# One group of half-array products in a slot, and the experts' products in one run

## The chip, the cores and the metric

The kernel runs on one core of one Trainium2 chip. The time is device microseconds (us) of one execution. It is the median of a few runs, and one more execution was recorded by the hardware profiler.

## The reference

Input x is (8, 512, 128) in float32: 8 batches of 512 tokens. Four blocks follow one another, each with a residual and a layer norm ahead of and behind it.

```
x = x + LN(attention(LN(x)))   # 16 heads of 8, distance bias -|i-j| * 0.5**h, softmax
x = x + LN(lora_ffn(LN(x)))    # base product + 8 gated rank-8 products
x = x + LN(wkv(LN(x)))         # LN inside; scans over 512 steps; sigmoid(r) * num/den @ Wo.T
x = x + LN(moe(LN(x)))         # 8 experts 128 -> 512 -> 128, relu, the top 2 of 8 weigh the sum
```

The attention's scores and all experts' products are most of the arithmetic. A batch needs the four blocks in order, and batches are independent.

## The kernel before, in words

All engines run one written-out order of steps, `PLAN` (`make_plan`, L77). Every step has a due time in *slots*, the list is sorted by it, and each engine issues its own share of the steps in that order; nothing is reordered when the kernel runs, and an engine that waits in one step holds everything behind it. A batch takes up 16 slots of attention (`SLOTS_OF_BATCH`), and its later steps (`CHAIN`, L64: the LoRA block, WKV, the gate) lie over the attention slots of the next two batches. Its experts begin at slot 40 from its base (`MOE_AT`), two units of `UNITS_E` a slot. So from slot 40 to slot 127 every slot holds attention for one batch, experts for another and some chain steps of a third, and the work repeats every 16 slots. Slots 0 to 39 have no experts; slots 128 to 133 have only the second half of the attention, and after them only chain and experts are left.

One slot of attention is four `event` steps (e = 0 to 3). In each, TensorE issues two products that use half of the array's rows each (L725): one of q and k for a head's row maxima, into one of two PSUM banks (`BANK_MAX[u % 2]`), and one for the exponentials of another head, six slots later in the pipeline (`LAG`), into one of two other banks (`BANK_EXP[v % 2]`). The two of a pair lie in different halves of the array. VectorE reads the first bank with a fused add and max (L930), ScalarE the second with an exp (L599), and GpSimd multiplies the diagonal block of that result by a table (L498). A pair must find both its banks read, so pair e = 2 waits for the readers of pair 0, and pair 3 for those of pair 1:

```
pe.wait_ge(S["s1_used"], n - 1)    # L735: VectorE has read unit n - 2
pe.wait_ge(S["exp_done"], n - 1)   # L751: ScalarE has read unit n - 2
```

`weigh` (L760) multiplies the four results of the slot before by the values: four float32 products of 9 columns each that share the array by columns. It waits for GpSimd's four multiplications (`near_done`).

An expert unit is `expert_up` (L809), which fills the one bank `BANK_Z` and waits until ScalarE has read the unit before; `hidden` (L643), ScalarE's relu of it; and `expert_down` (L820), which adds into `BANK_Y`. Both products are float32 over the whole array.

The chain steps on TensorE (transposes and projections) share one bank, `BANK_MISC`: each waits until the result of the step before has been copied out (`misc_free`). On VectorE they are `norm_stats` (L900), `normalize` (L909, which waits for an inverse root from GpSimd) and the elementwise steps of WKV, among them two scans and a reciprocal of 512 elements (L1026). In VectorE's queue they stand between the events of L930.

The slot before, on TensorE: up, [chain at .1], pair 0, pair 1, down of the unit before, [chain at .4], up, [chain at .6], pair 2, pair 3, weigh, down, [chain at .9]. On VectorE: pairs 0 and 1, chain steps of .4 to .6, pairs 2 and 3, chain steps of .9 to the next slot's .15.

Of the kernel before, what the change touches and what calls it, by code (L numbers as in the profile page):

```python
# [55 lines left out]
LAG = 6  # L56
# [20 lines left out]
def make_plan():  # L77

    steps = []

    def add(at, name, b, arg=None):
        steps.append((at, len(steps), name, b, arg))

    add(-30.0, "first_loads", 0)
    add(-29.0, "constants", 0)
    add(-6.0, "weights", 0)
    add(12.8, "tables", 0)
    for e in range(EXPERTS):
        add(12.9 + 0.25 * e, "fold", 0, e)
    for k, name in enumerate(("fold_gate", "b1_rows", "bias_out")):  # L90
        add(14.9 + 0.1 * k, name, 0)
    for b in range(BATCH):
        base = SLOTS_OF_BATCH * b
        for at, name in PREPARE + CHAIN:
            add(base + at, name, b)
        for k in range(STACK_DMAS):
            add(base + STACKS_AT + STACKS_EVERY * k, "stack", b, k)
        for g in range(GROUPS):
            add(base + HG * g + 4.19, "max_t", b, g)
            add(base + HG * g + LAG + 4.92, "head_out", b, g)  # L100
            add(base + HG * g + LAG + 5.4, "head_t", b, g)
        for s in range(STEPS):
            add(base + LAG + 1 + s + 0.8, "weigh", b, s)
        for e in range(EXPERTS):
            add(base + max(MOE_AT - 1.5, MOE_AT + 2 * e - 5.0), "share_row", b, e)
            add(base + MOE_AT + 2 * e - 1.3, "x_share", b, e)
        for n in range(UNITS_E):
            odd, at = n % 2, base + MOE_AT + n // 2
            add(at + (0.5 if odd else 0.0), "expert_up", b, n)
            add(at + (0.55 if odd else 0.05), "hidden", b, n)  # L110
            add(at + (1.3 if odd else 0.85), "expert_down", b, n)
    for s in range(SLOTS_OF_BATCH * BATCH + LAG):
        for e in range(HG):
            add(s + (0.2 if e < 2 else 0.7), "event", s, e)
    return [step[2:] for step in sorted(steps)]


PLAN = make_plan()


# [1031 lines left out]
```

## Time and profile before

| What | Value |
|---|---|
| Time, median of 3 runs | 1124.79 us (1124.12 to 1125.26) |
| The profiled execution | 1122.0 us, of it 1120.2 us span |
| TensorE (PE) busy | 970.6 us, 87% of the span |
| VectorE (DVE) busy | 671.3 us, 60% |
| ScalarE (ACT) busy | 537.3 us, 48% |
| GpSimd (POOL) busy | 495.1 us, 44% |
| Mean granted TensorE clock | 0.969 |

Shares are means over the span. TensorE is near its limit only from slot 40 on (from 276 us). Slot s of the text is found in the timeline by its pairs: slot 60 starts at 421.76 us, slot 76 at 539.19 us. A float32 product appears as two records of the same shape, and "x2" or "x8" is a run of records, whose starts tell more than their ends.

### The profile page before, as it was taken

The page shows a single profiled execution, that of the slowest core. Times are in us where ns is not written, and L with a number is a line of the kernel's source. Part 1 is how long each engine was busy: PE and PEld are TensorE (multiplying, and loading weights), DVE is VectorE, ACT ScalarE, POOL GpSimd, SP SyncE. Part 2 cuts the span into 40 slices and gives each one's busy share as a digit, 9 for nine tenths or more (in the row PEclk, how much of TensorE's full clock was granted, in tenths as well). Part 3 has the DMA queues.
Part 4 walks back from the last instruction along what each step waited for, and adds up shares of the span by engine and source line. Part 5 has one row for each costly group of instructions (what it writes and reads, how often), then busy time and mean ns, then how long its engine had stood idle before and what let it go on. Part 6 is the DMA issues. An engine that isn't in the chain of part 4 may idle for free.

```text
span 1120.2 us, 13593 instructions
## 1 busy us (share of the span) xinstructions
PE 970.6 (87%) x4053; PEld 344.2 (31%) x4053; DVE 671.3 (60%) x2179; ACT 537.3 (48%) x1005; POOL 495.1 (44%) x831
## 2 busy tenths in 40 slices
PE   2148777668999999999999999999999999888996
PEld 1011123122433333333333332333333333333332
DVE  2247567786678586777677768766776663335100
ACT  3016574444555555564546555655555555332332
POOL 3014354543555455456545544644554455332211
PEclk9999998776999999999999999999999999999999
DMA  3563022002301330024001410141001100200200
GB/s 75 77 191 58 11 59 37 10 20 69 55 29 27 71 65 29 15 66 82 30 10 44 94 45 10 39 90 43 20 1 39 39 20 1 66 19 0 66 20 10
DMA packets 40920, 49.14 MB, mean 44 GB/s; under 512 B 8333, under 2 KB 28998, under 8 KB 39302
## 3 DMA queue, kind: packets, MB, share of 16 engines
q1 hardware_dynamic: 35708, 43.54, 16.8%
q10 hardware_dynamic: 5138, 4.73, 1.5%
q8 instruction: 33, 0.54, 0.2%
q14 instruction: 41, 0.34, 0.1%
HBM read 39.18 MB, written 8.52 MB: 43 GB/s over the span
## 4 chain that ended last, share of the span: by engine, by line
PE 60%; DVE 19%; POOL 6%; issue 5%; DMA 3%; SPq 3%; ACT 2%; ACTq 2%; POOLq 0%; DVEq 0%
PE ps L675 56%; DVE biased L930 5%; PE ps L686 3%; SPq L382 2%; ACTq L545 2%; DVE normed_b L916 1%; DMA k_stack<-qk_parts_dram 1%; DVE mixed L1005 1%; DVE normed_d L916 1%; POOL qk_parts L483 1%; DVE normed_co L916 1%; DMA x_row<-shares 1%; PE ps L776 1%; POOL x_res L472 1%; DVE normed_a L916 1%
## 5 line engine op out<-in xcount | busy, mean ns | idle before, releaser
L930 DVE CUSTOM_DVE_ANT_0 biased<-ps,band 128x512 bf16<-128x512 f32 x512 | 330.8, 683 | 191.1 <-PE ps L675 189.9
L498 POOL TENSOR_TENSOR probs<-probs,near 128x128 f32<-128x128 f32 x512 | 237.7, 475 | 323.9 <-ACT probs L599 318.5
L599 ACT ACTIVATE probs<-ps 128x512 f32<-128x512 f32 x512 | 279.2, 598 | 64.5 <-PE ps L675 63.4
L649 ACT ACTIVATE hidden<-ps 128x512 f32<-128x512 f32 x256 | 152.9, 597 | 288.9 <-PE ps L675 288.8
L675 PE MATMUL ps<-hidden,w 128*128 128x512 f32 x512 | 282.7, 634 | 0.0
L675 PE MATMUL ps<-x_share,w 128*128 128x512 f32 x512 | 269.1, 607 | 1.4 <-POOL x_share L513 1.4
L675 PE MATMUL ps<-k_stack,q_stack 60*128 60x512 bf16 x512 | 173.3, 411 | 57.8 <-DVE maxima L930 28.9
L675 PE MATMUL ps<-q_stack,k_stack 62*128 62x512 bf16 x512 | 165.1, 400 | 3.5 <-DMA q_stack<-max_parts 2.7
L675 PE MATMUL ps<-probs,v_aug 128*9 128x512 f32 x1024 | 144.1, 637 | 4.6 <-POOL probs L498 4.6
L675 PEld LDWEIGHTS ps<-hidden,w 128*128 128x128 f32 x512 | 81.8, 189 | 150.8 <-issue 95.0
L513 POOL TENSOR_TENSOR x_share<-x_row,h_t_d 128x512 f32<-128x512 f32 x64 | 83.0, 1297 | 101.0 <-DMA x_row<-shares 53.6
L675 PEld LDWEIGHTS ps<-x_share,w 128*128 128x128 f32 x512 | 87.1, 191 | 92.9 <-issue 66.1
L675 PEld LDWEIGHTS ps<-k_stack,q_stack 60*128 60x128 bf16 x512 | 32.9, 95 | 225.1 <-issue 121.1
L902 DVE BATCH_NORM_STATS2 stats_do<-normed_do 128x6 f32<-128x128 f32 x32 | 6.9, 279 | 69.5 <-ACT normed_do L533 69.5
L940 DVE TENSOR_SCALAR max_parts<-ps 16x128 bf16<-16x128 f32 x32 | 8.8, 277 | 60.6 <-PE ps L758 60.2
L930 DVE DVE_READ_ACCUMULATOR2_ANT maxima<- 128x1 f32 x512 | 41.4, 81 | 0.0
L675 PEld LDWEIGHTS ps<-q_stack,k_stack 62*128 62x128 bf16 x512 | 31.1, 94 | 15.3 <-issue 6.8
L675 PEld LDWEIGHTS ps<-probs,v_aug 128*9 128x9 f32 x1024 | 15.3, 89 | 56.3 <-issue 44.5
L477 POOL TENSOR_TENSOR qk<-qk,qk_parts 128x512 f32<-128x512 f32 x16 | 18.3, 1159 | 29.5 <-ACT qk_parts L570 26.1
L1026 DVE RECIPROCAL den<-den 128x512 f32<-128x512 f32 x8 | 26.8, 3353 | 0.3
L776 PE MATMUL ps<-ident,heads_t 128*128 128x128 f32 x128 | 19.7, 276 | 4.2 <-ACT heads_t L607 4.2
L675 PE MATMUL ps<-h_t_a,wq 128*128 128x512 f32 x16 | 11.9, 831 | 12.5 <-ACT h_t_a L533 11.7
(194 smaller groups left out, 934.0 us busy)
## 6 DMA issues: line engine op xcount, KB each, us to landing
x_row<-shares SPq DMA_DIRECT2D x64, 256.0 KB, 3.8
qk_parts_dram<-qk_parts SPq DMA_DIRECT2D x96, 64.0 KB
q_stack<-qk_parts_dram SPq DMA_DIRECT2D x96, 64.0 KB
k_stack<-qk_parts_dram SPq DMA_DIRECT2D x16, 192.0 KB
x_in<-in_x SPq DMA_DIRECT2D x8, 256.0 KB, 4.0
k_stack<-qk_parts_dram SPq DMA_DIRECT2D x16, 128.0 KB
w<-in_w ACTq DMA_DIRECT2D x1, 2048.0 KB
q_stack<-max_parts SPq DMA_DIRECT2D x128, 2.0 KB
```

The lines of the kernel that those rows point to most:

```text
L382: sp.dma_start(in_rows[i][half, part].rearrange("d h n -> h d n"), qk_parts[i][HALF * half:HALF * half + HALF, part, :]).then_inc(S["parts ...
L498: pool.tensor_tensor(block_, block_, near[:, head(g, r), :], ALU.mult).then_inc(S["near_done"], 1)
L513: pool.tensor_tensor(x_share[:, n % 2, :], x_row[:, n % ROW_RING, :], h_t_d[:, b % 2, :], ALU.mult).then_inc(S["x_share_s"], 1)
L545: act.dma_start(dst, src).then_inc(S["loaded"], 16)
L599: act.activation(probs[:, step % 2, r, :], ps[:, BANK_EXP[v % 2], :], ACT.Exp, scale=SLOPES[head(step // NT, r)]).then_inc(S["exp_done"], 1)
L649: act.activation(hidden[:, n % 2, :], ps[:, BANK_Z, :], ACT.Relu).then_inc(S["hidden_s"], 1)
L675: return pe.matmul(out, lhs, rhs, start=start, stop=stop, skip_group_check=True, **kw)
L686: last = pe.transpose(misc[:, i * P:(i + 1) * P], src(i), ident[:])
L776: last = pe.transpose(misc[:, i * P:(i + 1) * P], heads_t[:, i * P:(i + 1) * P], ident[:])
L916: last = dve.tensor_scalar(normed[n][:, i, :], src[:, i, :], moments[n][:, i, 0:1], scale[:, i:i + 1], ALU.subtract, ALU.mult)
L930: dve.tensor_tensor_reduce(biased[:, u % 2, :], ps[:, BANK_MAX[u % 2], :], band[:, (NT - 1 - i) * P:(NT - 1 - i) * P + SEQ], 1.0, LOWEST, ...
L1026: dve.reciprocal(den[:], den[:]).then_inc(S["winv_s"], 1)
```

## The change

Only due times in `make_plan` change; no step is added or removed and no engine's code is touched.

```
         for s in range(STEPS):
-            add(base + LAG + 1 + s + 0.8, "weigh", b, s)
+            add(base + LAG + 1 + s + 0.21, "weigh", b, s)
...
-            add(at + (0.5 if odd else 0.0), "expert_up", b, n)
-            add(at + (0.55 if odd else 0.05), "hidden", b, n)
-            add(at + (1.3 if odd else 0.85), "expert_down", b, n)
+            add(at + (0.3 if odd else 0.0), "expert_up", b, n)
+            add(at + (0.31 if odd else 0.01), "hidden", b, n)
+            add(at + (1.05 if odd else 0.45), "expert_down", b, n)
     for s in range(SLOTS_OF_BATCH * BATCH + LAG):
         for e in range(HG):
-            add(s + (0.2 if e < 2 else 0.7), "event", s, e)
+            add(s + (0.2 if e < 2 else 0.22), "event", s, e)
```

The slot after it, on TensorE: up, down of the unit before, [chain at .1], pair 0, pair 1, weigh, pair 2, pair 3, up, [chain at .4], down, [chain at .6 and .9]. On VectorE: pairs 0 to 3 in a row, then all chain steps of the slot in a row, up to the next slot's .15. ScalarE and GpSimd have their four event steps in a row too, and the chain steps behind them. SyncE's steps keep their order.

## Rows read from the trace of the kernel before

**Rows 1.** Page, part 4: the chain that ended last, by engine.
```profile
PE 60%; DVE 19%; POOL 6%; issue 5%; DMA 3%; SPq 3%; ACT 2%; ACTq 2%; POOLq 0%; DVEq 0%
```
**Rows 2.** Windows: length, then busy of PE, PEld, DVE, ACT, POOL, granted clock, DMA.
```profile
168.20:276.20 108.00, 78.03 (x373) 24.61 (x372) 77.98 (x258) 48.00 (x89) 49.47 (x92) 0.75 0.15 35
...
421.80:539.20 117.40, 113.44 (x506) 40.81 (x506) 83.84 (x270) 64.88 (x123) 61.30 (x102) 1.00 0.20 46
...
950.00:1120.20 170.20, 148.39 (x386) 60.35 (x386) 42.35 (x144) 52.12 (x90) 42.26 (x48) 0.97 0.10 30
```
**Rows 3.** Timeline, TensorE in slot 61: start us, us, engine, line, operation, records.
```profile
429.43 0.39 PE L675 MATMUL ps<-k_stack,q_stack 60*128 60x512 bf16 x1
...
429.97 1.12 PE L675 MATMUL ps<-hidden,w 128*128 128x512 f32 x2
...
431.88 0.39 PE L675 MATMUL ps<-k_stack,q_stack 60*128 60x512 bf16 x1
...
432.42 1.05 PE L675 MATMUL ps<-probs,v_aug 128*9 128x512 f32 x8
...
433.40 1.13 PE L675 MATMUL ps<-hidden,w 128*128 128x512 f32 x2
...
435.32 0.39 PE L675 MATMUL ps<-k_stack,q_stack 60*128 60x512 bf16 x1
```
**Rows 4.** Timeline, TensorE where whole-array products follow one another.
```profile
955.92 1.02 PE L675 MATMUL ps<-x_share,w 128*128 128x512 f32 x2
956.78 1.02 PE L675 MATMUL ps<-hidden,w 128*128 128x512 f32 x2
```
**Rows 5.** Timeline, the readers of slot 61's pairs 0 and 1.
```profile
429.86 0.69 DVE L930 CUSTOM_DVE_ANT_0 biased<-ps,band 128x512 bf16<-128x512 f32 x1 [0.92 <-PE ps L675]
...
430.09 1.08 ACT L599 ACTIVATE probs<-ps 128x512 f32<-128x512 f32 x2
...
431.08 0.08 DVE L930 DVE_READ_ACCUMULATOR2_ANT maxima<- 128x1 f32 x1
```
**Rows 6.** Timeline, slot 66: a pair that waited for its bank.
```profile
466.62 0.08 DVE L930 DVE_READ_ACCUMULATOR2_ANT maxima<- 128x1 f32 x1
...
466.76 0.39 PE L675 MATMUL ps<-k_stack,q_stack 60*128 60x512 bf16 x1
```
**Rows 7.** Timeline, from `wkv_t` to `wkv_k`, slots 63 and 64.
```profile
444.06 0.63 PE L686 MATMUL ps<-ident,normed_c 128*128 128x128 f32 x4
...
446.68 0.93 DVE L1005 SCALAR_TENSOR_TENSOR mixed<-delta,mix_k,xs_t 128x512 f32<-128x512 f32 x1 [0.31 <-POOL delta L506]
...
447.96 1.02 PE L675 MATMUL ps<-mixed,wkk 128*128 128x512 f32 x2
```
**Rows 8.** Timeline, `q_mm` and its copy, slot 66.
```profile
469.85 1.13 PE L675 MATMUL ps<-h_t_a,wq 128*128 128x512 f32 x2
...
471.09 0.78 ACT L533 ACTIVATE qk<-ps,bq_scaled,q_scale 128x512 f32<-128x512 f32 x1 [0.44 <-PE ps L675]
```
**Rows 9.** Timeline, `norm_d` and `moe_t`, slot 68.
```profile
484.40 2.54 DVE L916 TENSOR_SCALAR normed_d<-x_res,moments_d,rstd_d 128x128 f32<-128x128 f32 x4 [0.87 <-POOL rstd_d L454]
...
487.00 0.65 PE L686 MATMUL ps<-ident,normed_d 128*128 128x128 f32 x4 [0.28 <-DVE normed_d L916]
```
**Rows 10.** Groups by form of VectorE from 421.7 to 538.9 us: busy, mean ns, idle before.
```profile
L1026 DVE RECIPROCAL den<-den 128x512 f32<-128x512 f32 x1 | 3.4, 3352 | 0.0
...
L916 DVE TENSOR_SCALAR normed_b<-x_attn,moments_b,rstd_b 128x128 f32<-128x128 f32 x4 | 2.5, 674 | 0.0
...
L916 DVE TENSOR_SCALAR normed_bo<-normed_bo,moments_bo,rstd_bo 128x128 f32<-128x128 f32 x4 | 1.2, 372 | 0.0
...
L902 DVE BATCH_NORM_STATS2 stats_bo<-normed_bo 128x6 f32<-128x128 f32 x4 | 0.9, 278 | 0.0
...
L906 DVE BATCH_NORM_AGGREGATE moments_bo<-stats_bo 128x2 f32<-128x6 f32 x4 | 0.4, 156 | 0.0
```
**Rows 11.** The same of GpSimd.
```profile
L472 POOL TENSOR_TENSOR x_res<-x_attn,normed_bo 128x512 f32<-128x512 f32 x1 | 1.3, 1281 | 0.7 <-DVE normed_bo L916 0.7
...
L454 POOL TENSOR_TENSOR rstd_bo<-var_eps_bo,minus_half 128x4 f32<-128x4 f32 x1 | 1.0, 1018 | 0.1
```

## The prediction

> **What bounds the kernel now.** I read the page's chain first: TensorE carries 60% of it, VectorE 19% [rows 1]. The windows say where. One full period of 16 slots (slots 60 to 75) takes 117.4 us, with TensorE busy 113.4 of them at full clock and VectorE 83.8; in slots 24 to 39, ahead of the experts, TensorE has only 78.0 of 108.0 us and a clock of 0.75, and VectorE is as busy as it is [rows 2]. So from slot 40 on the order is packed: 4.0 us of TensorE idle in 117.4. Whatever the change saves there must come out of the products' own spacing, and whatever wait it adds shows at once.
>
> **What the change saves.** I take the spacing of starts in slot 61, which has no chain step on TensorE [rows 3]: pairs 0 and 1 0.54, two whole-array products 1.91, pairs 2 and 3 0.54, weigh 0.98, two whole-array products 1.92: 5.89 us. Where whole-array products follow one another, each takes 0.86 [rows 4]. So a whole-array product costs 0.10 more when it is the first behind pairs or weigh, and about 0.10 more when pairs follow it. Before, all four of a slot pay one of these; after, only the first and the last of the run of four: 4 x 0.86 + 2 x 0.10 = 3.64 for 3.83, so 0.2 us less in a slot. Chain steps inside the run are whole-array as well and don't break it. Slots 40 to 133 have both kinds: 94 x 0.2 = 19 us. Weigh followed by pairs doesn't occur before. Its nearest rows are weigh followed by a whole-array product, 0.98, and the four streams without any switch, 0.86; I take 0.98 and keep 0.86 and 1.08 as ends (12 us less, 10 us more over those slots).
>
> The Trainium skill, TensorEngine Tiling (Array Packing), section Tiling Modes, says that changing the tiling mode drains the engine, while a change of tile does not. Counted so, a slot goes from five changes to four, one drain of the 0.1 kind less: 10 us in all. The rows give twice that, since the first weight load behind a change is exposed too; I keep the rows' 19.
>
> **What the new group costs by itself.** Call the start of pair 0 zero. VectorE starts on it at 0.43 and has read pairs 0 and 1 at 1.73; ScalarE's two exps run from 0.66 to 1.74 [rows 5]. A waiting pair starts 0.06 behind the end of the read [rows 6]. After the change pair 2 is due at 0.54 + 0.98 = 1.52 (pair 0 was read at about 1.15, no wait), and pair 3 at 1.74, but may start at 1.80: 0.06 us a slot, 1.0 in a period. Before, pair 2 came at 2.45 [rows 3], so VectorE could come to pair 0 more than 1 us late for nothing. Now every tenth that VectorE is late at pair 0 delays pair 3, and TensorE with it, by the same tenth. That is the heart of my forecast.
>
> The same Tiling page, section Performance Considerations, says that tiling speeds up TensorE but not the reading of PSUM. By the average it does no harm here (four reads of 0.65 are 2.6 us in a slot of 7.3); by place it decides, since all four pairs now come within 1.8 us.
>
> **How late VectorE is.** It has read pair 3 at about 3.25 plus its own lateness. The next pair 0 wants it at 5.74 + 0.43 + T (the slot's chain work on TensorE) plus the same lateness. So 2.9 us + T are left for all chain work of the slot, waits included, and nothing lies between its steps any more. Norms with aggregation take 1.3 (0.9 + 0.4), normalizing 1.2 alone and up to 2.5 beside GpSimd, the long reciprocal 3.35 [rows 10]; GpSimd's add takes 1.3 and its inverse root 1.0, about 1.3 with the step ahead of it [rows 11]. Walking through the period:
> - slot 61: `norm_bo` 1.25, GpSimd's add 1.4, `stats_c` 1.3 = 3.95, T = 0: late by 1.05 in slot 62; from there 0.2 in slot 63.
> - slot 64: mix, stats, product, scan, mix, normalize, scan: behind by 1.3 in slot 65; its reciprocal with the products around it (4.7) makes 1.3 again in slot 66.
> - slot 67: `norm_co` 1.85, GpSimd's add, `stats_d`, `max_parts`: 1.6 in slot 68.
> - slot 72: bias and stats, root on GpSimd, `norm_ao`: 0.5 in slot 73. There `stats_do`, `stats_b`, both normalizations (6.5 in all): 2.4 in slot 74.
> - `max_parts` ahead of pair 0 in three more slots: 0.2 each.
> Together 9.0 us. It is an estimate by these rows; were all normalizations 1.2, it would be about 5.
>
> **Chain steps on TensorE that lose their cover.** Steps due at .4 or .6 and .9 of a slot had pairs, weigh and whole-array products between them, and have one or none now.
> - `wkv_k`: 446.68 + 0.93 - 444.06 = 3.55, 3.6 from `wkv_t` with the release [rows 7]; between them now only the transposes (0.44), up and down (1.72): waits 1.4, not 0. `wkv_v` 0.2, and `wkv_r`, whose mix stands behind product and scan, 1.4.
> - `k_mm` stands right behind `q_mm`, whose copy ends at 471.09 + 0.78 - 469.85 = 2.02 [rows 8]: 2.08 for 0.86, waits 1.2.
> - `moe_t`: `norm_d` takes 2.54 [rows 9] and starts at 3.25 + 1.6; TensorE is there after up and down at 5.5: waits 1.9, for 0.28 before.
> - `outer_t` waits for `head_norm` behind `outer`: 0.8; the first down of a batch waits for `expert_sum` behind the exps: 0.4; `max_t` for the copy of `wkv_k`: 0.9, as now.
> Together 8.2 us.
>
> **The sum.** Idle in a period after: 1.0 + 9.0 + 8.2 = 18.2. Before it is 4.0 by the windows [rows 2]; since the ends of products are modelled, the starts say nearer 5. The waits that go (0.5 of weigh in slot 71, 0.9 of `lora_t`) are in those. So 18.2 - 5.0 - 16 x 0.2 = +10 us in 117.4. Slots 40 to 127 are 5.5 periods: +55, less 3 since the last period has no q and k of a next batch: +52. Slots 128 to 133 save 1.
> Slots 7 to 39: VectorE is the bound [rows 2]. Weigh moves ahead of pair 2 and waits for GpSimd's multiplications of the pair 3 just before, some 0.3 us a slot in slots without chain; chain waits as above in slots 24 to 39. I put +8, between 0 and +20.
> Slots 134 on: up and down alternate as before, and the tail is 170 us [rows 2]; only the spacing of chain steps becomes uneven: +1, between -3 and +6.
> All: +52 - 1 + 8 + 1 = +60. The profiled execution is 1122.0 us, so 1182; the median of the runs stands 2.8 above it: 1185.
>
> No edit touches SyncE's order or the DMAs; x rows for the experts are loaded a slot or more ahead, and `x_share` stands behind all four events on GpSimd, which removes one wait there (slot 71) and adds none that I find.
>
> **The rivals.**
> 1. *The switches win.* VectorE and the chain catch up in the longer run of whole-array products (3.6 us), the lateness stays near zero, and only pair 3's 0.06 is paid: -19 + 6 = -13, with weigh's ends -25 to -3: about 1112. For it: VectorE is busy only 71% of the period [rows 2]. Against it: the waits of `k_mm`, `wkv_k` and `moe_t` hang on nothing but adjacency, and are 4.2 us a period against 2.2 saved.
> 2. *Half the lateness.* Only the adjacency waits are paid in full, and VectorE is late by some 4 us a period: 13.2 - 8.2 = +5 us a period, 28 + 7 = +35: about 1160. For it: normalizing falls to 1.2 when GpSimd is idle [rows 10].
> 3. *The clock.* In slots 24 to 39, where TensorE is busy 72%, the granted clock is 0.75 of full, so part of the stretch ran at 1.2 for 2.4 GHz [rows 2]. After the change it has waits of 1.4 to 2.4 us in five slots of 16, between dense work. If one or two of these cost a stretch at half clock each period, some 2 to 4 us a period come on top: +11 to +22, about 1200. Against it: slot 66 has such a wait today, and the period's clock is full.
> 4. *No change*: the terms cancel, 1124.8 within 0.2%. It would need savings three times those of the rows, or half of them and hardly any wait.
>
> **How the numbers follow.** My case 0.60, rival 1 0.09, rival 2 0.16, rival 3 0.13, rival 4 0.02. The likeliest gives 1185, its own range 1165 to 1205 (lateness 5 to 12 a period, the early slots 0 to 20, weigh's ends). Taking in most of rivals 2 and 3: 1145 to 1210. What a measurement of this kernel can tell from no change is about 0.2%, 2.2 us. Faster 0.09, same 0.02, slower 0.89.
>
> **What would show it.** Right: in a period of 16 slots about 127 us for 117.4; TensorE busy 110 to 111 us of it; whole-array products 0.86 apart in their run; pair 3 most often 0.3 behind pair 2; TensorE's waits for VectorE's maxima over 8 us a period for 6 to 8 slots, and waits of over 1 us at `k_mm`, `wkv_k`, `wkv_r` and `moe_t`. Wrong: a period below 120 us, VectorE on pair 0 within 0.5 us in all slots, or a third of the loss outside slots 40 to 127.

## The result: 82 us slower, and the profile after

The changed kernel takes 1206.38 us (median of 4 runs, 1203.73 to 1209.77) against 1124.45 us of the kernel before in the same comparison: a ratio of 1.0729, 95% interval 1.0705 to 1.0754. The profiled execution is the slowest of the four, 1209.8 us with a span of 1208.0 us. It stands beside a profiled execution of before of 1122.0 us, so the two traces differ by 88 us, 6 more than the medians. In what follows "5.96 us for 5.88" means 5.96 where the kernel before (or, where it is said, the forecast) has 5.88.

The page of the kernel after, its chain by engine and its clock row:

```profile
PE 50%; DVE 29%; POOL 6%; issue 4%; ACT 4%; DMA 3%; SPq 3%; ACTq 2%; POOLq 0%; DVEq 0%
...
PEclk9999986667899999999999999999999999989999
```

VectorE's part of the chain rose from 19% to 29% and TensorE's fell from 60% to 50% [rows 1]. Next, windows of the kernel after over the same work as [rows 2] (length, then busy of PE, PEld, DVE, ACT, POOL, granted clock): slots 24 to 39, slots 60 to 75, and everything from slot 127 on.

```profile
178.40:305.30 126.90, 86.45 (x373) 26.42 (x372) 76.64 (x258) 47.95 (x88) 49.09 (x92) 0.66 0.14 30
463.30:589.60 126.30, 115.03 (x506) 42.33 (x504) 82.33 (x270) 68.30 (x122) 61.24 (x102) 0.99 0.19 43
984.00:1208.00 224.00, 194.83 (x565) 77.42 (x563) 63.42 (x201) 78.54 (x137) 64.21 (x85) 0.97 0.09 25
```

The period grew from 117.4 to 126.3 us, slots 24 to 39 from 108.0 to 126.9, and VectorE does less work per microsecond in both. From the starts of pair 0 in both traces the 88 us lie so:

| Stretch | Before, us | After, us | Difference | Forecast |
|---|---|---|---|---|
| up to slot 7 | 88.0 | 89.0 | +1.0 | 0 |
| slots 7 to 39 | 188.2 | 216.5 | +28.3 | +8 |
| slots 40 to 126 | 629.8 | 679.1 | +49.3 | +52 |
| slot 127 to the end | 214.2 | 223.4 | +9.2 | 0 |

One slot of the new group shows the heart of it. Slot 61 in the kernel after, timeline of TensorE, then rows of VectorE, ScalarE and TensorE's weight loads (PEld) from the same microseconds (start, us, engine):

```profile
471.19 0.39 PE L675 MATMUL ps<-k_stack,q_stack 60*128 60x512 bf16 x1
...
471.73 1.05 PE L675 MATMUL ps<-probs,v_aug 128*9 128x512 f32 x8
472.71 0.39 PE L675 MATMUL ps<-k_stack,q_stack 60*128 60x512 bf16 x1
...
472.98 0.39 PE L675 MATMUL ps<-k_stack,q_stack 60*128 60x512 bf16 x1
...
473.30 1.12 PE L675 MATMUL ps<-x_share,w 128*128 128x512 f32 x2
474.27 1.02 PE L675 MATMUL ps<-hidden,w 128*128 128x512 f32 x2
475.27 1.10 PE L675 MATMUL ps<-x_share,w 128*128 128x512 f32 x2
476.20 1.02 PE L675 MATMUL ps<-hidden,w 128*128 128x512 f32 x2
477.15 0.39 PE L675 MATMUL ps<-k_stack,q_stack 60*128 60x512 bf16 x1
```
```profile
472.84 0.08 DVE L930 DVE_READ_ACCUMULATOR2_ANT maxima<- 128x1 f32 x1
```
```profile
474.53 0.60 ACT L649 ACTIVATE hidden<-ps 128x512 f32<-128x512 f32 x1 [0.27 <-PE ps L675]
```
```profile
475.24 0.30 PEld L675 LDWEIGHTS ps<-x_share,w 128*128 128x128 f32 x2 [0.78 <-issue]
```

Weigh followed by a pair costs 0.98, as the forecast took it. VectorE has read pair 1 at 472.92 and pair 3 starts at 472.98: 0.27 behind pair 2, not 0.23. The whole-array run takes 0.97, 1.00, 0.93 and 0.95, together 3.85, where 3.64 was forecast and 3.83 was before: the third product, an up, needs the relu that ends at 475.13 (474.53 + 0.60), and its weights are loaded only at 475.24. So slot 61 takes 5.96 us for 5.88. Only where a chain step stands in the run (slots 67, 69 and 70) do 0.14 us come out as a gain.

Now the period slot by slot, from the starts of pair 0. "Late" is how much later than 0.42 us VectorE starts on pair 0.

| Slot | Before us, late | After us, late | What waits after |
|---|---|---|---|
| 60 | 7.67, 0.20 | 7.71, 0.20 | |
| 61 | 5.88, 0 | 5.96, 0 | up for the relu |
| 62 | 5.88, 0 | 6.50, 0.63 | pair 3 |
| 63 | 8.76, 0.13 | 9.95, 0 | `wkv_k`, counted up to slot 64 |
| 64 | 8.86, 0.20 | 11.39, 0.22 | `wkv_r`; some products at half clock |
| 65 | 7.32, 1.00 | 7.03, 0.86 | pair 3 |
| 66 | 9.04, 0.65 | 10.70, 0.98 | pair 3, `k_mm` |
| 67 | 6.43, 0 | 6.29, 0 | |
| 68 | 6.82, 0.20 | 8.39, 0.80 | pair 3, `moe_t` |
| 69 | 6.78, 0 | 6.64, 0 | |
| 70 | 6.32, 0 | 6.19, 0 | |
| 71 | 7.48, 0 | 6.96, 0 | |
| 72 | 8.26, 0.20 | 8.92, 0.20 | the first down for `expert_sum` |
| 73 | 6.77, 0 | 7.02, 0.40 | pair 3 |
| 74 | 8.18, 1.85 | 9.32, 2.05 | pairs 2 and 3 |
| 75 | 6.95, 0 | 7.27, 0 | `outer_t` |

Lateness is 4.4 us a period before and 6.4 after: it grew by only 2 us, but before almost nothing of it reached TensorE, and now nearly all does. Without a wait, pair 2 starts 1.52 us behind pair 0 and pair 3 0.23 behind pair 2; by these spacings pairs 2 and 3 together come 6.6 us a period late after the change, slot 64 left out. The waits of weight loads and products for VectorE's maxima, over the period before and then after:

```profile
PEld ps L675 <- DVE maxima L930: 6.9, 9, 1.6
...
PE ps L675 <- DVE maxima L930: 0.8, 1, 0.8
```
```profile
PEld ps L675 <- DVE maxima L930: 23.2, 31, 2.6
...
PE ps L675 <- DVE maxima L930: 4.6, 11, 1.6
```

The rows of weight loads say how often, not how much: they count all idle time that ended with VectorE's read, also where TensorE was busy with products meanwhile and lost nothing.

The uncovered chain steps are on the timeline of TensorE after: `wkv_t` to `wkv_k`, a down product to `wkv_r`, then `q_mm` to `k_mm`, then a down product to `moe_t`.

```profile
488.10 0.63 PE L686 MATMUL ps<-ident,normed_c 128*128 128x128 f32 x4
...
491.50 1.12 PE L675 MATMUL ps<-mixed,wkk 128*128 128x512 f32 x2 [1.05 <-DVE mixed L1005]
...
501.11 1.02 PE L675 MATMUL ps<-hidden,w 128*128 128x512 f32 x2
...
503.94 1.12 PE L675 MATMUL ps<-mixed,wkr 128*128 128x512 f32 x2 [1.80 <-DVE mixed L1005]
...
517.88 1.13 PE L675 MATMUL ps<-h_t_a,wq 128*128 128x512 f32 x2
519.95 1.13 PE L675 MATMUL ps<-h_t_a,wk 128*128 128x512 f32 x2 [0.95 <-ACT qk L533]
...
532.87 1.02 PE L675 MATMUL ps<-hidden,w 128*128 128x512 f32 x2
...
535.10 0.66 PE L686 MATMUL ps<-ident,normed_d 128*128 128x128 f32 x4 [1.21 <-DVE normed_d L916]
```

`k_mm` starts 2.07 us behind `q_mm` (forecast 2.08), `wkv_k` 3.40 behind `wkv_t` (forecast 3.6), `wkv_r` 2.83 behind down, which is a wait of 2.0 beyond the product's 0.86 (forecast 1.4), and `moe_t` 2.23 behind down, a wait of 1.4 (forecast 1.9).

### The profile page after: what moved, and what is told of

Same layout as the page of the kernel before. It is cut to its first block, busy times and chain, and to the rows that moved or that the text cites. A ratio compares the mean times of both kernels' runs of the same rounds, so it can differ in the third digit from the quotient of the medians.

```text
span 1208.0 us, 13593 instructions
## 1 busy us (share of the span) xinstructions
PE 995.2 (82%) x4053; PEld 357.1 (30%) x4053; DVE 660.6 (55%) x2179; ACT 556.5 (46%) x1005; POOL 491.8 (41%) x831
## 4 chain that ended last, share of the span: by engine, by line
PE 50%; DVE 29%; POOL 6%; issue 4%; ACT 4%; DMA 3%; SPq 3%; ACTq 2%; POOLq 0%; DVEq 0%
PE ps L675 47%; DVE biased L930 10%; PE ps L686 2%; DVE den L1026 2%; DVE mixed L1005 2%; SPq L382 2%; POOL x_res L472 2%; ACTq L545 1%; DVE normed_b L916 1%; DVE normed_ao L916 1%; DMA k_stack<-qk_parts_dram 1%; DVE normed_d L916 1%; DMA x_row<-shares 1%; DVE normed_bo L916 1%; DVE den L1013 1%
## 5 line engine op out<-in xcount | busy, mean ns | idle before, releaser
L675 PE MATMUL ps<-x_share,w 128*128 128x512 f32 x512 | 281.5, 632 | 6.9 <-POOL x_share L513 6.3
L675 PE MATMUL ps<-hidden,w 128*128 128x512 f32 x512 | 266.3, 602 | 0.0
L675 PE MATMUL ps<-k_stack,q_stack 60*128 60x512 bf16 x512 | 189.8, 430 | 84.1 <-DVE maxima L930 54.5
L675 PE MATMUL ps<-q_stack,k_stack 62*128 62x512 bf16 x512 | 182.9, 419 | 4.4 <-DMA q_stack<-max_parts 4.1
L675 PE MATMUL ps<-probs,v_aug 128*9 128x512 f32 x1024 | 150.0, 661 | 5.9 <-ACT heads_t L607 3.7
L675 PEld LDWEIGHTS ps<-hidden,w 128*128 128x128 f32 x512 | 93.4, 192 | 100.9 <-issue 100.0
L675 PEld LDWEIGHTS ps<-x_share,w 128*128 128x128 f32 x512 | 80.9, 190 | 101.1 <-issue 62.0
L675 PEld LDWEIGHTS ps<-q_stack,k_stack 62*128 62x128 bf16 x512 | 37.1, 95 | 16.7 <-ACT probs L599 7.8
L902 DVE BATCH_NORM_STATS2 stats_bo<-normed_bo 128x6 f32<-128x128 f32 x32 | 7.0, 281 | 32.7 <-ACT normed_bo L533 32.7
L776 PEld LDWEIGHTS ps<-ident,heads_t 128*128 128x128 f32 x128 | 16.6, 151 | 17.9 <-issue 17.9
```

The lines of the kernel that those rows point to most:

```text
L675: return pe.matmul(out, lhs, rhs, start=start, stop=stop, skip_group_check=True, **kw)
```

## The experiments

Four questions: is VectorE's lateness what costs; are the uncovered chain steps; what is different in the early slots and in the tail; and is the new order good anywhere. Each kernel is the changed one (or the one before, where it says so) with a few due times or one piece altered.

### VectorE's queue in the order of before

```
-            add(s + (0.2 if e < 2 else 0.22), "event", s, e)
+            add(s + (0.2 if e < 2 else third), "event", s, e)
...
-def run_plan(pieces):
+def run_plan(pieces, plan=None):       # VectorE alone is given make_plan(0.7), the others make_plan(0.22)
```

> The changed kernel, but VectorE alone issues its steps in the order of before: chain steps due at .4 to .6 between pairs 1 and 2, the rest behind pair 3. TensorE, ScalarE and GpSimd keep the new order. Theory 1 (VectorE comes late to pair 0, and each tenth of it delays pair 3 on TensorE): about 9 us a period of 16 slots were forecast as lateness; with fewer steps ahead of pair 0 some 3 remain, so 6 us a period and about 35 to 40 us in all come back: about 1170 us. Rival (the order on VectorE doesn't matter, its load or the products' spacing does): 1200 us or more. Second rival: the readers of pairs 2 and 3 now stand behind chain steps that wait for TensorE, and pair 0 of the next slot waits for them: no better than 1206.

Measured: 1182.26 us, ratio to before 1.0517 (1.0486 to 1.0549). 24 us come back, two thirds of what theory 1 asked for. Window of slots 60 to 75 in it:

```profile
452.30:573.80 121.50, 112.95 (x505) 42.66 (x504) 80.88 (x270) 68.15 (x122) 60.76 (x102) 1.00 0.19 44
```

The period falls from 126.3 to 121.5 us, its lateness from 6.4 to 4.2, and slots 62, 68 and 74 to 5.90, 6.55 and 8.58 us. The other engines' order was not touched, so the order of VectorE's queue is a cause by itself. Its price is about what the lateness fell by (2.1 us), plus `moe_t`'s wait, which goes as `norm_d` starts earlier, plus part of a clock effect told further down (slot 64 takes 10.54 us here for 11.39).

### The five chain steps behind the next slot's pair 3

```
-    (-13.1, "k_mm"), (27.9, "outer_t"), (32.1, "wkv_k"), (33.1, "wkv_r"), (36.9, "moe_t")
+    (-12.75, "k_mm"), (28.25, "outer_t"), (32.25, "wkv_k"), (33.25, "wkv_r"), (37.25, "moe_t")
...
+    # and split_* by +0.3 to +0.35, store_parts +0.3, gate +0.25, share +0.2, share_t +0.05
```

> The changed kernel, with k_mm, outer_t, wkv_k, wkv_r and moe_t due behind the next slot's pair 3 (.25) in place of .9 or .1, and the steps that follow them (split_*, store_parts, gate, share, share_t) shifted by up to half a slot. Theory 1 (these steps lost the cover of pairs, weigh and products, 1.2 + 0.8 + 1.4 + 1.4 + 1.9 = 6.7 us of waits a period): 30 to 40 us come back, about 1165 to 1175 us. Rival (TensorE's waits there only give VectorE the time to catch up; without them its lateness takes their place): less than half of that, above 1190 us.

Measured: 1183.76 us, ratio 1.0541 (1.0514 to 1.0567): 23 us come back, between the two. In the period the rival holds: 126.3 became 123.6 us only. Slots 63 and 64 shrink from 21.3 to 15.2 us and slot 66 from 10.7 to 7.65, but slot 65 grows from 7.03 to 12.68, with VectorE 3.96 us late. The timeline of VectorE there:

```profile
482.15 2.04 DVE L1013 TENSOR_TENSOR_SCAN den<-td_row,exp_k 128x512 f32<-128x512 f32 x1
484.12 0.72 DVE L1005 SCALAR_TENSOR_TENSOR mixed<-delta,mix_r,xs_t 128x512 f32<-128x512 f32 x1
484.76 1.40 DVE L916 TENSOR_SCALAR normed_a<-x_in,moments_a,rstd_a 128x128 f32<-128x128 f32 x4
486.08 1.21 DVE L1017 TENSOR_TENSOR_SCAN num<-td_row,kv 128x512 f32<-128x512 f32 x1
487.22 0.39 DVE L1019 TENSOR_SCALAR den<-den 128x512 f32<-128x512 f32 x1
487.53 0.68 DVE L930 CUSTOM_DVE_ANT_0 biased<-ps,band 128x512 bf16<-128x512 f32 x1
```

The whole pack of slot 64 stands ahead of pair 0 of slot 65. TensorE's waits at `wkv_k` and `wkv_r` had given VectorE the time for it; without them it is late instead. Not all of that is the queue's: of the 5.65 us by which slot 65 grew, 3.1 are lateness, about 0.9 is `wkv_r`, which now stands in it, and the rest fits some products at half clock, as this one of 1.02 us elsewhere:

```profile
490.58 1.92 PE L675 MATMUL ps<-x_share,w 128*128 128x512 f32 x2
```

More came back in slots 24 to 39: 115.1 us where the changed kernel takes 126.9.

### Slots 0 to 39 in the order of before

```
+            add(s + (0.2 if e < 2 else 0.7 if s < 40 else 0.22), "event", s, e)
+            add(... + (0.8 if base + LAG + 1 + s < 40 else 0.21), "weigh", b, s)
```

> The changed kernel, with the pairs and weigh of slots 0 to 39 in the order of before, all else changed. The two traces put 28 us of the loss into slots 7 to 39 (80.2 to 89.6 us and 108.0 to 126.9 us). Theory 1 (the order of pairs, weigh and chain does it there too): 25 to 30 us come back, about 1178 us. Rival (the stretch was slower for its lower clock, and the lower clock comes from something else, as the different phase at which the first slots start): under 12 us, above 1194 us.

Measured: 1179.23 us, ratio 1.0491 (1.0448 to 1.0534): 27 us come back. Slots 24 to 39:

```profile
169.50:277.90 108.40, 78.19 (x373) 24.54 (x372) 77.90 (x258) 47.92 (x89) 49.34 (x92) 0.75 0.16 35
```

108.4 us and a clock of 0.75, as before the change [rows 2]. The order of pairs and weigh carries the whole loss of this stretch, and the lower clock came with it.

### The group of pairs alone

```
-            (0.3 if odd ...), (0.31 if odd ...), (1.05 if odd else 0.45)
+            (0.5 if odd ...), (0.55 if odd ...), (1.3 if odd else 0.85)
```

> Half of the change: pairs 0 and 1, weigh, pairs 2 and 3 in one group as in the changed kernel, but the experts' products due as before (up .5 for the odd unit, down .85 and 1.3). The four whole-array products of a slot still follow one another between two groups, so TensorE saves the same switches, and VectorE's order is the changed one. Theory 1 (the loss is VectorE's lateness and chain steps without cover): a wait changes by a product's length here and there, the time stays within 1190 to 1215 us. Rival (the experts' new places cause a good part): 1175 us or less.

Measured: 1189.31 us, ratio 1.0600 (1.0569 to 1.0632). It lies at the edge that theory 1 gave, 0.7 us outside, and far from the rival: of the 82 us, 67 come with the group of pairs alone. (This kernel keeps the changed kernel's order on VectorE and the uncovered chain steps, so it does not split these two.)

### The experts' run alone

```
-            add(s + (0.2 if e < 2 else 0.22), "event", s, e)
+            add(s + (0.2 if e < 2 else 0.7), "event", s, e)      # and weigh at .8, as before
```

> The other half of the change: the experts' products due as in the changed kernel, pairs 2 and 3 at .7 and weigh at .8 as before. Up and down of the unit before stand ahead of pair 0, up and down between pairs 1 and 2: two runs of two products and as many switches as before. VectorE's order is that of before. Theory 1 (the loss comes from the group of pairs): 1117 to 1135 us, with pair 2 due 2.45 us behind pair 0 as before, and some tenths a period for steps that lose a product's cover. Rival (the experts' new places by themselves cost what the change cost above the group alone, some 17 us): 1138 us or more.

Measured: 1135.04 us, ratio 1.0112 (1.0078 to 1.0146): +12 us, at the end of theory 1's range and more than it named. In the periods little happens (118.1 us for 117.4). The profiled execution is the slowest of its kernel and 16 us longer than that of before; the largest part in one stretch lies from slot 127 on, 220.6 us for 214.2. TensorE's waits of the last batch there:

```profile
1043.63 0.66 PE L686 MATMUL ps<-ident,normed_d 128*128 128x128 f32 x4 [2.44 <-DVE normed_d L916]
...
1060.45 1.12 PE L675 MATMUL ps<-x_share,w 128*128 128x512 f32 x2 [2.52 <-POOL x_share L513]
...
1064.68 1.37 PE L675 MATMUL ps<-share_t,b 8*128 8x512 f32 x2 [1.24 <-ACT moe_t L653]
```

The same three waits stand in the kernel before as 1.45, 1.37 and none, and in the changed kernel as 2.44, 2.55 and 1.24. A step due at .4 and one due at .9 now have one product between them and not two, while the pair of steps from .9 to .4 has three. I read this so: in a stretch where the chain is what TensorE waits for, the uneven cover costs at the thin side and pays nothing at the thick one. The three waits are together 3.4 us longer than before, and the products take another 2.9 us, at a granted clock of 0.96 for 0.97:

```profile
915.60:1136.20 220.60, 194.62 (x564) 76.99 (x563) 63.38 (x201) 77.81 (x136) 64.36 (x84) 0.96 0.09 26
```
```profile
905.90:1120.20 214.30, 191.71 (x566) 76.06 (x565) 63.49 (x202) 77.58 (x137) 64.30 (x84) 0.97 0.09 26
```

The two halves of the change, 67 and 12 us, add up to 79 of its 82.

### One step uncovered, in the kernel before

```
-    (-13.1, "k_mm")
+    (-13.35, "k_mm")
```

> The kernel before, with one step moved: k_mm due right behind q_mm, as in the changed order, but with pairs 2 and 3, weigh and a product behind it, no longer ahead of it. Theory 1 (a step that needs the shared bank waits for the copy of the one before, 2.08 us from start to start, whatever the rest of the order is): k_mm starts 2.08 us behind q_mm, slot 66 grows by 1.2 us from 9.04, and seven batches add 8 us: about 1131 us. Rival (TensorE makes it up, since the waits of slot 66 for VectorE go in return): within 3 us of 1123.

Measured: 1131.09 us beside 1122.97, ratio 1.0083 (1.0053 to 1.0113): +8.1 us. The timeline of TensorE:

```profile
471.78 1.12 PE L675 MATMUL ps<-h_t_a,wq 128*128 128x512 f32 x2
473.85 1.12 PE L675 MATMUL ps<-h_t_a,wk 128*128 128x512 f32 x2 [0.95 <-ACT qk L533]
```

2.07 us from start to start, slot 66 10.26 for 9.04 us. The price of an uncovered step is shown by itself, with nothing else changed.

### Short normalizations, before and after

```
-    for i in range(NT):
-        last = dve.tensor_scalar(normed[n][:, i, :], ...)     # 4 x 128x128
+    dve.tensor_scalar(<all four tiles>, ..., scale[:, 0:1], ...)   # 1 x 128x512
```

One operation with the first tile's mean and scale takes the place of four. It leaves out the other tiles' own mean and scale, so these two kernels compute wrong values and serve for times alone.

> The kernel before with each normalization as one operation of 128x512 instead of four of 128x128 (all four tiles use the first tile's mean and scale). This takes 0.5 to 1.8 us off VectorE eight times a period. It is the base for the next run. Theory 1: TensorE is packed and VectorE may be late, so the middle gains little, 1 to 2 us a period, and the early slots and the tail something: 1095 to 1112 us. Rival (VectorE's load counts everywhere): below 1085 us.

> The changed kernel with the same short normalizations. Theory 1 (VectorE's lateness at pair 0, 6.4 us a period in the trace of the changed kernel, and the wait of moe_t are what the change costs): lateness falls to about 3 us, moe_t waits 1.5 us less, so 5 us a period come back against 1 to 2 before: the change then costs some 55 us against its base, not 82, about 1155 us. Rival (the price is the waits on ScalarE, GpSimd and the shared bank): the cost against its base stays above 72 us.

Measured: 1098.87 us and 1172.80 us, ratios to the kernel before 0.9781 (0.9745 to 0.9817) and 1.0428 (1.0382 to 1.0474). The change costs 73.9 us against this base, for 82: the rival's side of the line. But inside the period it costs 5.2 us for 8.9 (120.7 against 115.5), as theory 1 said, though some 1.5 of the 3.7 us are a clock effect told further down, which this trace does not have in that period. The early slots cost nearly as much as with the long normalizations (slots 24 to 39: 119.6 against 102.5, which is 17.1 for 18.9). I read it so: less work on VectorE helps where the run of whole-array products gives it room, and little in the slots that have no such run.

### The three repairs together

The edits of the first three kernels in one.

> The changed kernel with the three repairs of the first runs together: VectorE's order as before, the five chain steps behind the next slot's pair 3, and slots 0 to 39 in the order of before. Alone they gave 24, 23 and 27 us. Theory 1 (three separate causes, overlapping only in slots 7 to 39, where the first two gave some 5 and 13 us): about 1206 - 24 - 23 - 27 + 15 = 1147 us, 1140 to 1155. Rival (one cause, which each repair moves on): 1165 us or more.

Measured: 1168.18 us, ratio 1.0411 (1.0376 to 1.0445). The rival holds: the repairs don't add. Slots 7 to 39 are nearly back, but a period still takes about 123 us, since slot 65 (13.48 us for 7.32) still finds VectorE 3.7 us late with its queue in the old order. Part of these 13.48 us is again `wkv_r` and products at half clock.

### Weigh alone behind the pairs, in the early slots

```
+            add(... + (0.8 if base + LAG + 1 + s < 40 else 0.21), "weigh", b, s)
```

> The changed kernel, with weigh alone in slots 0 to 39 back behind pairs 2 and 3 (.8), the pairs still in one group. Theory 1 (in the early slots too it is VectorE's lateness at pair 0, 24.9 us in slots 24 to 39 for 10.9 before): weigh's place hardly matters, less than 6 us come back of the 28 lost there: 1200 us or more. Rival (the prediction's own step: weigh ahead of pair 2 waits for GpSimd's multiplications of the pair 3 just before): 12 us or more come back, 1194 us or less.

Measured: 1195.97 us, ratio 1.0643 (1.0605 to 1.0681): 10 us come back, between the two. Slots 24 to 39 take 116.2 us for 126.9. The waits in these slots say which mechanism it is. First the kernel before, then the changed one, then this one:

```profile
PEld ps L675 <- DVE maxima L930: 24.8, 26, 2.2
...
DVE biased L930 <- PE ps L675: 9.3, 8, 4.2
...
PEld ps L675 <- POOL probs L498: 4.8, 3, 4.0
```
```profile
PEld ps L675 <- DVE maxima L930: 39.0, 28, 5.2
...
DVE biased L930 <- PE ps L675: 21.1, 12, 4.4
...
PEld ps L675 <- POOL probs L498: 4.3, 5, 2.5
```
```profile
PEld ps L675 <- DVE maxima L930: 38.1, 31, 4.3
...
DVE biased L930 <- PE ps L675: 9.9, 6, 4.1
```

The wait of weigh's weight loads for GpSimd did not grow (4.8 to 4.3), so the rival's mechanism is not it. What doubled is VectorE's own wait for a pair, 9.3 to 21.1, and with weigh behind the pairs it is back at 9.9. The reading that fits: where VectorE is the bound, weigh between pairs 1 and 2 leaves it without a pair to read for a microsecond or two, then its chain work makes it late for the next slot (lateness in these 16 slots: 11.0 us before, 24.9 after, 13.4 here). The 10.7 us do not come from a higher clock: it stays at 0.68 here, and TensorE is busy as long as in the changed kernel (86.7 us, and 86.5 there):

```profile
178.00:294.20 116.20, 86.72 (x373) 27.53 (x372) 76.12 (x258) 49.67 (x88) 49.76 (x92) 0.68 0.13 31
```

The other 8 us of the stretch come back only with the order of the pairs too, and with them the clock of 0.75.

### The new order only where it is free

```
+    def grouped(s):
+        return 40 <= s < 128 and s % 16 in GROUPED      # (3, 5, 6, 7), then (5, 6, 7)
...
+    # event, weigh, expert_up, hidden, expert_down: the new due times in grouped slots, the old ones elsewhere
```

> The kernel before, with the new order only in slots 40 to 127 whose number mod 16 is 3, 5, 6 or 7. In the changed kernel's trace these slots start with VectorE on time and have no uncovered chain step: 6.29 for 6.43, 6.64 for 6.78, 6.19 for 6.32 and 6.96 for 7.48 us. Theory 1 (the saving of 0.15 us a slot is real where VectorE is on time): 0.9 us a period, 5 us in all: 1117 to 1120 us, faster than the kernel before. Rival (what is saved comes back as a wait in the next slots, 68 and 72): within 1.5 us of before.

Measured: 1124.95 us beside 1123.60, ratio 1.0015 (0.9992 to 1.0038): no change. The rival held in slot 68: 8.78 us for 6.82, of which 0.86 is a product that moves over from the grouped slots behind it (slot 69 has its first down ahead of pair 0, so it falls into slot 68 as slots are counted here). VectorE had `norm_co`, `head_norm` and `stats_d` in a row in grouped slot 67:

```profile
482.76 0.87 DVE L910 BATCH_NORM_STATS2 stats_d<-x_res 128x6 f32<-128x128 f32 x4 [0.89 <-POOL x_res L480]
```

Without anything between them it waited 0.89 us for GpSimd's add and came 1.66 us late to the next pair 0. Slot 67 in the changed kernel had looked free because its cost fell into slot 68.

> As the run before it (the kernel before, the new order in a few slots of 40 to 127), but only in slots whose number mod 16 is 5, 6 or 7. In that run slot 67, grouped, left VectorE 1.66 us late for slot 68, which took 8.78 us for 6.82, while slots 69 to 71 together took 18.82 for 20.58. Theory 1 (the group pays where VectorE is on time and nothing is uncovered, and slot 67 alone spoiled it): slots 69 to 71 keep 1.8 us, slot 68 takes the product that moves over (0.9), so 0.9 us a period, 5 us in all: 1117 to 1120 us. Rival (any slot that is grouped hands its lateness on): within 1.5 us of before.

Measured: 1119.51 us beside 1122.69, ratio 0.9977 (0.9955 to 1.0000). The time lies in the expected range, the gain of 3.2 us is less than the 5 expected, and the traced period is 116.5 us for 117.4:

```profile
418.80:535.30 116.50, 113.00 (x505) 41.24 (x504) 83.69 (x270) 65.48 (x122) 61.20 (x102) 1.00 0.20 46
```

Slots 68 to 71 take 26.50 us together for 27.40. The interval just reaches 1, so this is a likely gain of 0.2%, not a proven one.

## Where the prediction was right and where it was wrong, point by point

The direction held, and so did the mechanism in slots 40 to 126, where the total came out as forecast partly by luck. The time (1206.4 us for a forecast of 1185) is inside the stated range of 1145 to 1210 but just outside the likeliest case's own range, which ended at 1205. The terms for slots 7 to 39 and from slot 127 on were badly off.

- **Saving of the switches, 0.2 us a slot: mis-sized.** It comes out as 0.14 in slots 67, 69 and 70, which have a chain step. In slot 61 it is gone. The step that failed is "4 x 0.86 + 2 x 0.10 = 3.64": an up product needs the relu of the up before it, and with one product between the two it comes too early: the third of the run starts when the relu is done. The run takes 3.85 us.
- **Pair 3, 0.06 us a slot: held**, 0.05 in every slot where VectorE is on time. Weigh followed by a pair at 0.98 held too.
- **VectorE's lateness, 9.0 us a period: mis-sized.** It measured 6.4 us, and with pair 3's own wait the pairs of a period come 6.6 us late where the sum had 10.0. Single slots: 0.63 for 1.05 in slot 62, 0.86 and 0.98 for 1.3 in slots 65 and 66, 0.80 for 1.6 in slot 68, 2.05 for 2.4 in slot 74. The normalizations took less than I gave them where they no longer ran beside GpSimd (`norm_co` 1.28 in the changed kernel for 1.85; GpSimd was busy for a third of it, and for nearly nine tenths before). That nearly all of it reaches TensorE, which was the heart of the forecast, shows in slots 62, 65, 66, 68, 73 and 74, and by the first experiment.
- **Uncovered chain steps, 8.2 us a period: held** in place, and in size for `k_mm` (1.2, shown by itself in the kernel before) and within 0.6 us for `wkv_k` and `moe_t`, which waited less, and `wkv_r`, which waited more. They are not free to remove: the second experiment turned part of them into lateness.
- **The clock, given as rival 3 with 0.13: it happened in part.** At the start of slots 48, 64, 80 and 96 of the changed kernel's trace some 3 us run at half clock, behind the waits around `wkv_k`; slot 112 doesn't have it. Windows of the kernel after, slot 64:

```profile
494.00:498.00 4.00, 4.00 (x18) 0.75 (x15) 2.50 (x8) 2.01 (x4) 1.17 (x3) 0.62 0.01 2
498.00:505.00 7.00, 5.11 (x13) 1.55 (x11) 6.94 (x19) 1.35 (x3) 3.40 (x5) 1.00 0.18 39
```

  Slot 64 takes 11.39 us there, and 9.90 in the kernel with slots 0 to 39 in the order of before, where the clock stays full with the same order of steps. So about 1.5 of the 8.9 us of the period are the clock's, and 7.4 the order's, for the forecast 10. The nearly right total of slots 40 to 126 (+49.3 for +52) is luck in part: the pairs' lateness was put 3.4 us a period too high, and against it stand the clock, which the sum had at nothing, and the saving of the switches, which was put too high.
- **Slots 7 to 39, +8 with 20 as the end: this step failed.** It measured +28.3. I had named weigh's wait for GpSimd as the mechanism; that wait did not grow. In its place VectorE's waits for a pair rose from 9.3 to 21.1 us in slots 24 to 39 and fell to 9.9 with weigh back behind the pairs: the bound engine has nothing to read while weigh runs. Beside it, pair 0 of the next slot follows pair 3 at once, with no run of whole-array products for the chain work to hide in. My own rule (2.9 us + T left for chain work) held for slots with experts only; without them it is by the same sum 3.6 us less, below zero when T is small, and I never wrote it down for these slots.
- **From slot 127 on, 0: this step failed** by 9.2 us. Up to the pairs of slot 133 3.2 of them are lost, where the sum had a saving of 1: the group of pairs alone loses 4.1 there and the experts' run alone nothing. Behind slot 133 6.0 are lost: the experts' run alone loses 6.5 there and the group alone 1.7. I had called this last part "only the spacing of chain steps becomes uneven" and put an end at +6.
- The prediction named a third of the loss outside slots 40 to 127 as a sign that it is wrong. It is 38 of 88 us, 44%. By that mark the forecast of the whole was a good deal weaker than its number.

The rule of the Trainium skill cited in the prediction (TensorEngine Tiling (Array Packing), section Tiling Modes: a change of the mode drains the engine) gave, with the rows' price of 0.1 us for one change, a saving of 0.1 us a slot; the traces show 0.14 where nothing else waits, between it and my 0.2. The other of that page of the Trainium skill (section Performance Considerations: tiling doesn't speed up the reading of PSUM) agrees with the trace: pair 3 starts 0.06 us behind the read of pair 1 (472.98 for 472.92 in slot 61).

What stays open: how the 18.9 us of slots 24 to 39 split between weigh's place (10.7 us by one run), VectorE's queue (6.4) and the chain steps (11.8). The parts are measured one at a time and overlap. The lower clock of this stretch (0.66 for 0.75, with TensorE busy 86.5 us for 78.0 on the same 373 products) runs through them, and no run separates its share. Why the clock fell in slot 64 in some traces and not in others with the same order of steps was not tested.

## What to carry to other kernels

Products put side by side to save switches also put their readers side by side: with two banks, the third of a group starts when the first is read, so every tenth by which the reader comes late is a tenth on the engine that bounds the kernel, where the group that was split in two forgave a microsecond (slot 65 before: VectorE 1.00 us late, pair 2 still 2.45 us behind pair 0). Before closing a gap on the bound engine, list what the gap hid: the reader's lateness, the copies that steps on a shared bank wait for, and the relu between two products; and do it again for each stretch, since here the stretch without the covering work lost more than its share (28 of the 88 us, in 188 of the 1120 us). A regrouping can still pay in the slots whose queues are empty, but a slot that looks free may have handed its cost to the next one.

## What the hardware showed that was not expected

- One operation of 128x512 in place of four of 128x128 for each normalization (with the values left wrong) takes 24 us off the kernel before (1098.87 for 1122.97), though VectorE is busy only 60% of its span. Most of it lies outside the packed periods (115.5 for 117.4 us each).
- The same normalization of four tiles takes from 1.28 to 1.85 us (`norm_co`) when only its place changes.
- The denominator scan of 512 took 2.04 us in four batches of the kernel with the five chain steps moved and 1.61 to 1.79 in four batches of the one with VectorE's old order, where it takes 1.2 in the kernels before and after. Only its place among the other engines' steps differs; the cause was not tested.
